# Far keys as four 32-column TensorE products in plain float32, computed between the near projections

**Trace summary.** How to read it: one execution, slowest core, us unless ns; L and a number is a source line. 1 busy time by engine, 2 the same in 40 slices (tenths; PEclk the granted TensorE clock), 3 DMA queues, 4 the chain that set the end, 5 groups by cost and what they waited for, 6 DMA issues and landing times.

```text
span 186.4 us, 2988 instructions; the slowest of 8 cores (185.3 to 186.4 us)
## 1 busy us (share of the span) xinstructions
PE 173.7 (93%) x1112; PEld 149.3 (80%) x1112; DVE 134.6 (72%) x228; ACT 108.4 (58%) x194; POOL 32.4 (17%) x59
## 2 busy tenths in 40 slices
PE   7689988999999989999999999997889999899991
PEld 2689988999999979998977757874568788688990
DVE  1277287466967699498627797998897999767462
ACT  4365454347727790592353587589998976645210
POOL 2000002000000000000020146000264642653400
PEclk9999999999999999999999999999999999999998
DMA  7799999999999997100000116000000001523413
GB/s 126 239 346 280 325 320 345 301 320 294 317 298 324 327 318 269 41 0 0 0 0 4 28 28 225 0 4 2 4 0 0 0 4 56 134 91 82 143 60 113
DMA packets 11518, 26.87 MB, mean 144 GB/s; under 512 B 1264, under 2 KB 2928, under 8 KB 11504
## 3 DMA queue, kind: packets, MB, share of 16 engines
q1 hardware_dynamic: 11504, 26.68, 45.4%
HBM read 24.32 MB, written 2.10 MB: 142 GB/s over the span
## 4 chain that ended last, share of the span: by engine, by line
PE 60%; DVE 19%; DMA 12%; issue 3%; ACT 2%; SPq 2%; DVEq 0%; ACTq 0%
PE psum L613 8%; DMA bgB<-in_bgB 8%; PE psum L615 8%; PE psum L614 8%; DVE nmax L1218 7%; PE psum L633 7%; PE psum L634 5%; PE psum L635 5%; DMA in_ring<-in_xT 4%; DVE pT L1235 3%; PE psum L878 3%; PE psum L636 3%; PE psum L665 2%; PE psum L670 2%; DVE xT L1079 2%
## 5 line engine op out<-in xcount | busy, mean ns | idle before, releaser
L633 PE MATMUL psum<-xT 128*128 128x258 f32 x128 | 44.1, 344 | 3.4 <-DVE xT L1079 1.8
L1079 DVE TENSOR_TENSOR xT<-in_ring,xT 128x1024 fp32r<-128x1024 f32 x29 | 35.1, 1222 | 14.0 <-ACT xT L454 14.0
L634 PE MATMUL psum<-xT 128*128 128x258 f32 x128 | 36.7, 286 | 0.0
L635 PE MATMUL psum<-xT 128*128 128x258 f32 x128 | 36.5, 285 | 0.0
L454 ACT CAST xT<-in_ring 128x1024 fp32r<-128x1024 f32 x29 | 30.2, 1054 | 9.6 <-DMA in_ring<-in_xT 9.5
L633 PEld LDWEIGHTS psum<-xT 128*128 128x128 f32 x128 | 24.7, 193 | 5.8 <-DVE xT L1079 2.5
L636 PE MATMUL psum<-xT 128*128 128x130 f32 x128 | 29.0, 226 | 0.0
L397 POOL TENSOR_SCALAR pT<-expT 128x1024 fp32r<-128x1024 f32 x16 | 22.0, 1373 | 38.3 <-ACT expT L553 37.3
L634 PEld LDWEIGHTS psum<-xT 128*128 128x128 f32 x128 | 24.9, 195 | 0.1
L1235 DVE TENSOR_TENSOR pT<-expT,pT 128x1024 fp32r<-128x1024 f32 x16 | 20.9, 1305 | 5.5 <-POOL pT L397 5.5
L635 PEld LDWEIGHTS psum<-xT 128*128 128x128 f32 x128 | 24.6, 192 | 0.0
(11 more groups left out here) (190 smaller groups left out, 329.8 us busy)
## 6 DMA issues: line engine op xcount, KB each, us to landing
in_ring<-in_xT SPq DMA_DIRECT2D x29, 512.0 KB, 12.9
xl<-in_x SPq DMA_DIRECT2D x8, 512.0 KB, 14.6
xadd<-in_x SPq DMA_DIRECT2D x4, 512.0 KB, 5.4
in_ring<-in_xT SPq DMA_DIRECT2D x6, 256.0 KB, 6.5
out_y<-ostage SPq DMA_DIRECT2D x6, 256.0 KB, 3.0
out_y<-ostage SPq DMA_DIRECT2D x4, 128.0 KB, 2.0
wgtT<-in_wgtT SPq DMA_DIRECT2D x1, 256.0 KB, 13.3
theta<-theta SPq DMA_DIRECT2D x4, 64.0 KB, 2.0
```

The source lines that it names most:

```text
L633: nc.tensor.matmul(gram_bank(b, GRAM_C)[:, 0:SYMW], own[:, 0:P], own[:, 0:SYMW], start=first, stop=last)
L634: nc.tensor.matmul(gram_bank(b, GRAM_A)[:, 0:SYMW], low[:, 0:P], own[:, 0:SYMW], start=first, stop=False)
L635: nc.tensor.matmul(gram_bank(b, GRAM_B)[:, 0:SYMW], low[:, P:2 * P], own[:, 0:SYMW], start=first, stop=last)
L1079: tt(xT_lo(n), xt_in[:, n % XRING], xT_hi(n), ALU.subtract).then_inc(tr_lo, 1)
```

**Starting point.**

| | us |
|---|---|
| median of 3 runs (lowest to highest) | 187.57 (187.42 to 188.15) |
| the profiled execution: time, span of its slowest core | 187.91, 186.4 |
| TensorE busy in the span | 173.7 (93%) |
| VectorE busy | 134.6 (72%) |
| ScalarE busy | 108.4 (58%) |
| GpSimd busy | 32.4 (17%) |
| 64 KB DMA theta to theta, issue to landing, median | 2.0 |

**Computes.**

```python
# layer 0, x: [4, 256, 64, 64], n = 4096
f = einsum('bni,bim->bnm', theta_x, phi_x) / n
y = einsum('bnm,bmi->bni', f, g_x)
wy = einsum('ci,bihw->bchw', w_w, y) + w_b
x = (wy - mean(wy)) * rsqrt(var(wy) + 1e-5) * gamma + beta + x
# layer 1
theta = conv1x1(x, theta_w, theta_b)               # 32 rows, 4096 queries
phi = maxpool2(conv1x1(x, phi_w, phi_b))           # 32 rows, 1024 keys
g = maxpool2(conv1x1(x, g_w, g_b))                 # 128 rows, 1024 values
attention = softmax(einsum('nid,ndj->nij', theta, phi), -1)
out = conv1x1(einsum('ncj,nij->nci', g, attention), out_w, out_b)
return gamma * out + x
```

**Modification.** The four far "t" steps leave the common order, which becomes four "t" and eight "g". The raw columns of the far chunks are loaded a second time, into `x_plain` (512 KB each, once the Gram stage is done). Behind the second near projection TensorE multiplies them with the 32 key columns of the folded weight `w32`, in plain float32 and unsplit; far chunk j goes to the 32 output partitions that begin at 32 j, in one bank. VectorE pools all four at once, ScalarE biases them twice (float32 and fp32r), and GpSimd copies the first row group, subtracts, and copies the third; four DMAs from the sync queue write the second. ScalarE's steps are put into another order, the transposes for `wxh` use bank 0 instead of 2, and the first energies wait for the new semaphores. The split of the weight for the far keys (`W_TA`) is gone. The x splits of the far chunks stay, since the values need them.

```diff
@@ -52,9 +52,9 @@
...
-PROJECTED = "ttttttttgggggggg"
+PROJECTED = "ttttgggggggg"
 PROJECTIONS = [("tp" if kind == "t" else "g", PROJECTED[:i].count(kind)) for i, kind in enumerate(PROJECTED)]
-WEIGHT_X_STEP = PROJECTIONS[PROJECTIONS.index(("tp", NC - 1)) + 1]
+WEIGHT_X_STEP = ("g", 0)
 BANKS_P = 4
@@ -70,8 +70,7 @@
...
 W_GH, W_GL = 0, KT * DV
-W_TA = W_GL + KT * DV
-W_SET = W_TA + KT * P
+W_SET = W_GL + KT * DV
@@ -153,6 +152,9 @@
...
         xadd = sb("xadd", [P, 2, KT, CH])
+        x_plain = sb("x_plain", [P, NC - NT, KT, CH])
+        keyp, key_b, key_h, key_l = sb("keyp", [P, PCH]), sb("key_b", [P, PCH]), sb("key_h", [P, PCH], F32R), sb("key_l", [P, PCH])
+        key_bias = sb("key_bias", [P, 1])
         nmax, den = sb("nmax", [P, 2, TL]), sb("den", [P, 2, TL])
@@ -205,6 +207,10 @@
...
         one_rows = sem("one_rows")
+        plain_in = [sem(f"plain_in{j}") for j in range(NC - NT)]
+        key_bias_set, keys_mm, keys_pool = sem("key_bias_set"), sem("keys_mm"), sem("keys_pool")
+        keys_biased, keys_hi, keys_lo, keys_second, keys_moved = \
+            sem("keys_biased"), sem("keys_hi"), sem("keys_lo"), sem("keys_second"), sem("keys_moved")
         g_mm, g_raw, g_bias = sem("g_mm"), sem("g_raw"), sem("g_bias")
@@ -267,6 +273,9 @@
...
             return bank("g", p)
+
+        keys_bank = psum[:, 2]
+        FAR = [(slice(j * D, (j + 1) * D), slice((NT + j) * PCH, (NT + j + 1) * PCH)) for j in range(NC - NT)]
@@ -325,8 +334,16 @@
...
+            sp.wait_ge(gram_mm, NP)
+            for j in range(NC - NT):
+                sp.dma_start(x_plain[:, j], x_v[:, :, (NT + j) * CH:(NT + j + 1) * CH]).then_inc(plain_in[j], 16)
+
             for m in range(NT):
+                if m == 3:
+                    sp.wait_ge(keys_hi, 1)
+                    for rows, part in FAR:
+                        sp.dma_start(phi4[D:2 * D, part].bitcast(F32), key_h[rows].bitcast(F32)).then_inc(keys_second, 16)
                 sp.wait_ge(th_hi, m + 1)
@@ -386,7 +403,27 @@
...
-            for p in range(NC):
+            def far_keys_out():
+
+                pool.wait_ge(keys_biased, 1)
+                for j, (rows, part) in enumerate(FAR):
+                    nc.gpsimd.tensor_scalar(phi4[0:D, part], key_b[rows], 1.0, 1.0, ALU.mult, ALU.mult).then_inc(keys_moved, 1)
+                    pool.wait_ge(keys_moved, j + 1)
+                pool.wait_ge(keys_hi, 1)
+                nc.gpsimd.tensor_tensor(key_l[:], key_b[:], key_h[:], ALU.subtract).then_inc(keys_lo, 1)
+                pool.wait_ge(keys_lo, 1)
+                for j, (rows, part) in enumerate(FAR):
+                    nc.gpsimd.tensor_scalar(phi4[2 * D:3 * D, part], key_l[rows], 1.0, 1.0, ALU.mult, ALU.mult).then_inc(keys_moved, 1)
+                    pool.wait_ge(keys_moved, len(FAR) + j + 1)
+
+            pool.wait_ge(bias_ev, 1)
+            for rows, _ in FAR:
+                ins = nc.gpsimd.tensor_copy(key_bias[rows], sm[D:2 * D, S_BT:S_BT + 1])
+            ins.then_inc(key_bias_set, 1)
+            for p in range(2):
+                keys_out(p)
+            far_keys_out()
+            for p in range(2, NT):
                 keys_out(p)
@@ -482,13 +519,16 @@
...
-            def weight_tp_hi():
-                act.wait_ge(w_sum, 1)
-                nc.scalar.copy(wk(W_TA, P)[:, :, 0:2 * D], w32[:, :, DV:W1]).then_inc(w_hi, 1)
-
             def weight_g_hi():
...
                 nc.scalar.copy(wk(W_GH, DV), w32[:, :, 0:DV]).then_inc(w_hi, 1)
+
+            def far_keys_biased():
+
+                act.wait_ge(keys_pool, 1)
+                act.wait_ge(key_bias_set, 1)
+                nc.scalar.activation(key_b[:], keyp[:], ACT.Identity, bias=key_bias[:]).then_inc(keys_biased, 1)
+                nc.scalar.activation(key_h[:], keyp[:], ACT.Identity, bias=key_bias[:]).then_inc(keys_hi, 1)
@@ -567,22 +607,23 @@
...
                 act.wait_ge(wx_mm, 1)
-                nc.scalar.copy(wxh[:], psum[:, 2, 0:C]).then_inc(wx_hi, 1)
+                nc.scalar.copy(wxh[:], psum[:, 0, 0:C]).then_inc(wx_hi, 1)
...
                     exponent1(e)
-                if kind == "tp" and p < NT:
+                if kind == "tp":
+                    if p == 2:
+                        far_keys_biased()
                     theta_hi(p)
-                if i >= 1 and PROJECTIONS[i - 1][0] == "tp":
-                    phi_hi_out(PROJECTIONS[i - 1][1])
-                if kind == "tp":
                     if p == 1:
-                        weight_tp_hi()
-                    if p == 2:
+                        phi_hi_out(0)
+                        scaled_w()
+                        phi_hi_out(1)
                         weight_g_hi()
-                    if p == NT:
-                        scaled_w()
+                    if p == 3:
+                        phi_hi_out(2)
+                        phi_hi_out(3)
                 else:
@@ -795,21 +836,19 @@
...
-            def project_theta(p):
-
-                pe.wait_ge(xs_lo, p + 1)
-                if p == NT:
-                    pe.wait_ge(w_lo, 1)
-                x_p = xs(p)
+            def project_far_keys():
+
+                pe.wait_ge(w_sum, 1)
                 for k in range(KT):
-                    w = wk(W_TA, P)[:, k]
-                    ins = split_product(psum[0:2 * D, tp_bank(p)], w[:, 0:2 * D], w[:, 2 * D:4 * D], x_p[:, 0, k], x_p[:, 1, k],
-                                        k == 0, k == KT - 1)
-                ins.then_inc(th_mm, 1)
+                    for j, (rows, _) in enumerate(FAR):
+                        if k == 0:
+                            pe.wait_ge(plain_in[j], 16)
+                        ins = nc.tensor.matmul(keys_bank[rows], w32[:, k, W1 - D:W1], x_plain[:, j, k], start=(k == 0), stop=(k == KT - 1))
+                ins.then_inc(keys_mm, 1)
...
                 if p == 0:
-                    pe.wait_ge(w_lo, 2)
+                    pe.wait_ge(w_lo, 1)
                 pe.wait_ge(xs_lo, p + 1)
@@ -826,7 +865,7 @@
...
                 for k in range(KT):
-                    ins = nc.tensor.transpose(psum[:, 2, k * P:(k + 1) * P], sww_s[:, k], ident[:])
+                    ins = nc.tensor.transpose(psum[:, 0, k * P:(k + 1) * P], sww_s[:, k], ident[:])
                 ins.then_inc(wx_mm, 1)
@@ -836,7 +875,9 @@
...
                     pe.wait_ge(th_lo, NT)
-                    pe.wait_ge(phi_lo, NC)
+                    pe.wait_ge(phi_lo, NT)
+                    pe.wait_ge(keys_second, 16 * len(FAR))
+                    pe.wait_ge(keys_moved, 2 * len(FAR))
                     pe.wait_ge(wx_lo, 1)
@@ -944,19 +985,18 @@
...
                         pe.wait_ge(phi_pool, b + 1)
-                        pe.wait_ge(th_lo, min(b + 1, NT))
+                        pe.wait_ge(th_lo, b + 1)
                     else:
...
                     project_g(p)
-                elif p < NT:
+                else:
                     project_second(p)
-                else:
-                    project_theta(p)
                 if (kind, p) == ("tp", 1):
...
                     weight_product(3, slice(0, DV))
-                if (kind, p) == ("tp", NC - 1):
+                    project_far_keys()
+                if (kind, p) == ("tp", NT - 1):
                     weight_x_product()
@@ -1149,12 +1189,8 @@
...
-            def weight_tp_lo():
+            def weight_g_lo():
                 dve.wait_ge(w_hi, 1)
-                tt(wk(W_TA, P)[:, :, 2 * D:4 * D], w32[:, :, DV:W1], wk(W_TA, P)[:, :, 0:2 * D], ALU.subtract).then_inc(w_lo, 1)
-
-            def weight_g_lo():
-                dve.wait_ge(w_hi, 2)
                 tt(wk(W_GL, DV), w32[:, :, 0:DV], wk(W_GH, DV), ALU.subtract).then_inc(w_lo, 1)
@@ -1165,7 +1201,7 @@
...
                 dve.wait_ge(wx_hi, 1)
-                tt(wxl[:], psum[:, 2, 0:C], wxh[:], ALU.subtract).then_inc(wx_lo, 1)
+                tt(wxl[:], psum[:, 0, 0:C], wxh[:], ALU.subtract).then_inc(wx_lo, 1)
@@ -1197,6 +1233,10 @@
...
+            def pool_far_keys():
+                dve.wait_ge(keys_mm, 1)
+                nc.vector.tensor_reduce(pool_grid(keyp[:]), pooled(keys_bank), AX.XY, ALU.max).then_inc(keys_pool, 1)
+
             def pool_g(p):
@@ -1251,14 +1291,12 @@
...
                     pool_phi(p)
-                    if p < NT:
-                        theta_lo(p)
+                    theta_lo(p)
                     if p == 0:
...
                     if p == 1:
-                        weight_tp_lo()
                         weight_sum(1, slice(0, DV))
-                    if p == 3:
+                        pool_far_keys()
                         weight_g_lo()
...
                     pool_g(p)
```

**Estimate beforehand.** TensorE was taken to bound the kernel: value projections 4.4 us earlier, but first energies, waiting for all keys, only 3.4; less about 0.4 for contention and waits, 3.0 us off 187.57 gives 184.6 us, range 182.9 to 187.3.

**Effect.** Change in run time: -1.5%.

The changed kernel takes 185.04 us (median of 5 runs, 184.72 to 185.91), the kernel before 188.15 us in the same comparison (187.42 to 188.24). The ratio is 0.9847, with a 95% interval of 0.982 to 0.9874: about 2.9 us less.

What follows compares the result with a forecast made beforehand.

Steps and rivals of the forecast that it cites:

- the sum of 3.0 us: Whole kernel: first energies 3.4 us earlier, about 0.4 us lost behind them, net 3.0 us off 187.57 us.
- The price of the products: Far key products on TensorE: 0.89 us per 512-column product; 1.8 us with four column groups at once, 7.1 us one by one.
- The first value product: Value projections on TensorE, behind far keys, last near projections and a transpose: start about 109.3 instead of 113.7 us, 4.4 us earlier.
- The place where TensorE would be free for the energies: Just ahead of the first energies: TensorE would be there at 113.6 us, before the last key is whole at about 114.2.
- The gain is cut short by the key copies: GpSimd ahead of the first energies: from 109.2 us, 13 operations, some 0.37 us apart, to about 114.2; energies only 3.4 us earlier.
- Loss behind the first energies: After the first energies, order unchanged: about 0.4 us may go in contention and waits for DVE.
- The small DMAs end near there as well: Ahead of the first energies: the four small DMAs, 2 us each to land, end near GpSimd's last key, about 114.2 us.
- The strongest way to the other side: Far keys on TensorE: column groups do not overlap, 7.1 instead of 1.8 us, kernel about 189.9 us; slower given 0.14.

**Why the prediction was right, and where it was off.**

It was right in the outcome, 184.6 us with a range of 182.9 to 187.3 against 185.04 us measured, and in the mechanism: TensorE gains by column groups that work at the same time, and GpSimd's key copies cut the gain short. That the sum of 3.0 us came out so closely is partly luck, since two of its terms were off by 0.4 to 0.5 us each and cancelled, and since the price of a product was taken from a row that was misread. Times below are moved to the clock of the kernel before (0.74 us off those of the profiled execution after), so that both start from the same first pooling of a near projection at 104.01 us.

- **Main cause.** The change is faster because four far key products of 32 output columns run in TensorE at the same time; by this, and less GpSimd's copies, the first energies start 2.95 us earlier. With all of them in one column group the same 16 instructions took 7.00 us, in two groups 3.58 us, in four 1.90 us, and the kernel went from 1.44% slower than before over 0.5% faster to 1.5% faster. The four split projections that they replace took 5.7 us, and TensorE had no idle time there to lose instead. So plain float32 alone does not pay: one by one its products cost more than the split ones. Split products in four column groups were not tried.
- **The price of the products.** Forecast: 1.8 us if the groups overlap, 7.1 us if not. Measured: 1.90 and 7.00 us. The price came from a row of 0.89 us that was read as eight instructions of 128 columns; the timeline of the kernel before (101.75 us) has them 64 columns wide. In the changed kernel eight with 128 columns took 1.00 us. As an estimate from that row, the far products would take 2.0 us in four groups and 8.0 us one by one. So the forecast hit 1.90 and 7.00 us more closely than its reading deserved. The Trainium skill, page "TensorEngine Tiling (Array Packing)", section Key Properties, says that different tiles can execute in parallel; the trace agrees (3.7 times as quick with four as with one). The Trainium skill's page "TensorE: Matmul & The Clock Gate", Part 3, gives 2.38 times for three column tiles of 512 columns; here two groups gave 1.96 and four 3.7 times, and three were not run.
- **The first value product.** Forecast: at 109.3 us, 4.4 us earlier. Measured: at 110.11 - 0.74 = 109.37 us. The start was right and the gain too large. The forecast set it against 113.7 us from the chain of waits, which counts a matmul from the end of the one before; in the timeline, where 109.37 us is read too, the product started at 113.42 us before. So TensorE gained 4.05 us. The place where TensorE would be free for the energies, 113.6 us, was forecast in agreement with that.
- **The gain is cut short by the key copies.** Forecast: GpSimd starts at 109.2 us and ends at 114.2; measured 109.2 and 115.24 - 0.74 = 114.5 us. The start was met by two small errors that cancelled: the products ended 0.2 us later than forecast, and the pooling behind them did not wait for VectorE, which had stood idle for 0.19 us. The 13 operations took 5.3 us and not 5.0: the copies start 0.37 us apart as priced, but from a subtraction to the copy behind it it is 0.54 to 0.56 us. With 0.2 us more from the last key to the first matmul, the energies start 2.95 us earlier and not 3.4. This term was mis-sized by 0.45 us.
- **Loss behind the first energies.** Forecast 0.4 us for contention and waits for VectorE; measured none (68.76 us before, 68.67 after, from the first energies to the end). This is the other term that was mis-sized, by 0.5 us to the other side. The sum of 3.0 us, against about 2.9 measured, came out by the two together.
- **The small DMAs end near there as well.** Right: without four of GpSimd's copies the energies moved by 0.23 us only, though GpSimd was done 1.4 us earlier, and the DMAs' landing, 0.3 us ahead of GpSimd's end in the changed kernel, is the likely next release.
- **What the forecast left out.** It took ScalarE's new order as given, with no price. It was needed: with the order of before, the scaled weight came so late that TensorE idled 3.97 us, and the kernel took 1.0% more than before. Nor did it price what the four DMAs spare ScalarE: with four ScalarE operations in their place the first energies came 1.4 us later and the kernel took 0.3% more than before.

The strongest way to the other side (groups that do not overlap, 189.9 us) had the right price: run by itself it came to 1.0144 times the kernel before, 190.3 us on its 187.57.

**What to carry to other kernels.**

When a product has few output rows, count how many can stand side by side in TensorE's columns: here two groups cut the time of the products to 51% and four to 27%, and 16 plain float32 instructions in four groups took 1.90 us where 24 split ones in a row took 5.7 us. Then follow what these products feed: of 4.05 us won on TensorE 2.95 arrived, because a row of short copies on GpSimd and four small DMAs came behind them. With less work for TensorE the small operations on ScalarE that others wait for came to the front too; 1.64 us put ahead of one input there cost more than twice that at the end, 3.5 us.

**What the runs showed of the hardware that was not expected.**

- An idle TensorE can cost more than the idle time, since the granted clock fell behind it. With ScalarE's order of before, TensorE stood idle for 3.97 us, and the clock went from 1.00 to a mean of 0.62 and 0.70 in the next two stages of 5 us of one core. With ScalarE writing the second row group it fell to 0.66 on one core behind a stage in which TensorE was busy for 3.24 us of 5; another core of that execution was busy for 3.23 us in the same stage and stayed at 1.00. Three of its eight cores lost 1.6 us behind the first energies, five did not.
- The order in which the program goes round the column groups made no difference (1.90 us and 1.95 us for the products), though chunk by chunk puts both halves of a chunk into one group in a row. The small differences in the starts (7 and 13 ns apart) speak for TensorE as what interleaves them, which is not proven.
- With ScalarE writing the second row group, so with four DMAs fewer in the middle of the kernel, the last stores ended about 1 us later behind VectorE's last operation on seven of eight cores of the one profiled execution. The cause was not found.
